# Expert outputs added to the output rows in HBM by indirect transfers, in place of a gather-and-combine stage

**Profile.** The page is one execution under the profiler, slowest core; times in us unless marked ns, Lnnn a source line. Parts: engine busy times, 40 slices in busy tenths (PEclk is TensorE's granted clock), DMA queues, the critical chain, the costliest instruction groups (busy, mean ns, idle before and its releaser), DMA issues. The chain is left out here.

```text
span 1328.1 us, 17913 instructions
## 1 busy us (share of the span) xinstructions
PE 993.5 (75%) x5373; PEld 777.4 (59%) x5374; DVE 806.4 (61%) x1641; ACT 558.3 (42%) x862; POOL 477.1 (36%) x404
## 2 busy tenths in 40 slices
PE   6959949863776948999999997405169999999920
PEld 2547737641444736666676675304159999999820
DVE  1656855637994428999999995878643333333213
ACT  1338952115773325556555562101044444445400
POOL 6020015420001143554555551544624334344245
PEclk9969979985996979999999999755579999999965
DMA  9213000000000163453453420011243322232034
GB/s 329 104 56 122 0 1 0 0 0 0 0 0 13 47 92 55 49 71 55 51 71 51 56 36 1 0 64 60 83 131 109 81 83 86 88 106 86 13 98 138
DMA packets 57117, 82.53 MB, mean 62 GB/s; under 512 B 7706, under 2 KB 48435, under 8 KB 54643
## 3 DMA queue, kind: packets, MB, share of 16 engines
q1 hardware_dynamic: 52724, 70.23, 23.2%
q0 software_dynamic: 4352, 11.81, 2.8%
HBM read 60.78 MB, written 21.23 MB: 62 GB/s over the span
## 5 line engine op out<-in xcount | busy, mean ns | idle before, releaser
L1248 PE MATMUL ps<-s_exp_and_cauchy,s_value_blocks 128*128 128x282 f32 x576 | 158.4, 412 | 2.6 <-issue 2.6
L1354 DVE TENSOR_REDUCE s_chunk_sums<-s_exp_and_cauchy 128x141 f32<-128x1128 f32 x64 | 152.5, 2385 | 0.0
L1772 POOL TENSOR_TENSOR s_hidden_low<-s_hidden,s_hidden_high 128x360 fp32r<-128x360 f32 x64 | 78.1, 1224 | 169.0 <-ACT s_hidden_high L1875 169.0
L1216 POOL TENSOR_TENSOR s_value_blocks<-s_values,s_head_sum 128x1024 f32<-128x1024 f32 x32 | 75.5, 2359 | 156.5 <-PE ps L1280 151.2
L1874 ACT ACTIVATE s_hidden<-ps 128x360 f32<-128x360 f32 x128 | 60.5, 473 | 139.1 <-PE ps L1738 137.6
L1248 PEld LDWEIGHTS ps<-s_exp_and_cauchy,s_value_blocks 128*128 128x128 f32 x576 | 102.2, 189 | 24.7 <-issue 3.2
L1738 PE MATMUL ps<-s_w_high,s_hidden_low 128*120 128x256 f32 x384 | 107.7, 280 | 0.0
L1738 PE MATMUL ps<-s_w_low,s_hidden_high 128*120 128x256 f32 x384 | 107.5, 280 | 0.0
L1738 PE MATMUL ps<-s_w_high,s_hidden_high 128*120 128x256 f32 x384 | 107.5, 280 | 0.0
L1738 PE MATMUL ps<-s_xT_high,expert_w_high 128*128 128x360 f32 x256 | 90.8, 355 | 11.4 <-ACT s_hidden_high L1875 10.1
L1236 PE MATMUL ps<-qT,s_key_blocks 128*128 (+1 forms) x576 | 82.8, 301 | 10.1 <-POOL s_key_blocks L1207 10.1
(11 more groups left out here) (285 smaller groups left out, 2376.9 us busy)
## 6 DMA issues: line engine op xcount, KB each, us to landing
s_values<-values SPq DMA_DIRECT2D x128, 128.0 KB, 4.1
expert_w<-in_w_dram SPq DMA_DIRECT2D x16, 1024.0 KB, 6.2
expert_rows<-zero_rows SPq DMA_DIRECT2D x8, 720.0 KB, 9.1
s_rows<-expert_rows SPq DMA_DIRECT2D x8, 720.0 KB
expert_outputs<-s_out SPq DMA_DIRECT2D x16, 360.0 KB, 3.1
patches<-in_patches_dram SPq DMA_DIRECT2D x2, 1536.0 KB, 12.2
values<-s_v SPq DMA_DIRECT2D x6, 384.0 KB, 2.5
out_dram<-s_y SPq DMA_DIRECT2D x6, 384.0 KB, 2.8
```

What stands on the lines that cost most here:

```text
L1216: nc.gpsimd.tensor_tensor(vb[:, n, 0:NKC - 1, :], v8[:, slot, 0:NKC - 1, cols], same_head, ALU.mult).then_inc(vb_ready, 1)
L1248: nc.tensor.matmul(o_pw, vb[:, n, j, :], pw[:, n, j, :], start=(j == 0), stop=(j == NKC - 1), skip_group_check=True)
L1354: return nc.vector.tensor_reduce(zs[:, n, cols], pw[:, n, 0:NKC - 1, cols].rearrange("p j l -> p l j"), AX.X, ALU.add)
L1772: raw.tensor_tensor(hidl[:, f, cols], hid[:, r % RING, :], hidh[:, f, cols].bitcast(F32), ALU.subtract).then_inc(low_ready[r % 2], 1)
```

**Old kernel.**

- time, median of 3 runs: 1330.64 us (1328.92 to 1331.72)
- profiled execution, its own time: 1329.84 us
- span of its trace: 1328.1 us
- TensorE busy, share of the span: 75%
- VectorE busy: 61%
- ScalarE busy: 42%
- GpSimd busy: 36%

**Task.**

```python
def _L1_ffn_ref(x, router_w, w1, w2):        # x is the layernorm of h; 8 experts, top 2
    logits = xf @ router_w.T
    probs = jax.nn.softmax(logits, axis=-1)
    k_probs, k_idx = jax.lax.top_k(probs, K)
    k_probs = k_probs / jnp.sum(k_probs, axis=-1, keepdims=True)
    flat_e = k_idx.reshape(-1)
    onehot = jax.nn.one_hot(flat_e, E, dtype=jnp.int32)
    rank = jnp.take_along_axis(jnp.cumsum(onehot, axis=0) - 1, flat_e[:, None], axis=1)[:, 0]
    keep = rank < capacity
    slot = jnp.minimum(rank, capacity - 1)
    dispatched = jnp.where(keep[:, None], xf[token_id], 0.0)
    buf = jnp.zeros((E, capacity, H), x.dtype).at[flat_e, slot].add(dispatched)
    h = jax.nn.silu(jnp.einsum('ech,ehf->ecf', buf, w1))
    out_buf = jnp.einsum('ecf,efh->ech', h, w2)
    pair_out = out_buf[flat_e, slot] * keep[:, None].astype(x.dtype)
    combined = jnp.sum(pair_out.reshape(N, K, H) * k_probs[..., None], axis=1)
    return combined.reshape(B, T, H) + x
...
    h = h + _L1_ffn_ref(_layernorm(h, axis=-1), ...)
```

**Change tried.** The stage `combine` is removed, and with it the table `expert_outputs`. Each scattered row is 4 values longer (1040 bytes in place of 1024): the token's index, its two pair weights and its first expert. Empty slots carry the index of a spare row behind the output, so the output has 720 rows more, filled with zeros in the scan stage. `route` stores the residual H to the output chunk by chunk. In `experts`, VectorE works out for each expert the weight and the output row of each slot by five small instructions, scales each output block as it leaves PSUM, and GpSimd adds the block to the output in HBM by an indirect transfer that accumulates; the output tile is free again when all six adds of the expert have landed.

```diff
+META = 4
+RW = D + META
+OUT_ROWS = NP + CAPP
...
-            nc.gpsimd.memset(k.zeros[:], 0.0).then_inc(zeroed, 1)
+            nc.gpsimd.memset(k.zeros[:, :, 0:D], 0.0).then_inc(zeroed, 1)
...
+            sp.dma_start(k.zeros[:, :, D:RW], k.dram["unfilled"]).then_inc(marked, 16)
             sp.wait_ge(zeroed, 1)
+            sp.wait_ge(marked, 16)
+            sp.dma_start(k.out[NP:OUT_ROWS, :].rearrange("(t r) d -> r t d", r=CR), k.zeros[:, :, 0:D]).then_inc(k.zero_filled, 16)
             for e in range(E):
                 sp.dma_start(k.slots_dram[CAPP * e:CAPP * e + CAPP, :].rearrange("(t r) d -> r t d", r=CR),
                              k.zeros[:]).then_inc(k.zero_filled, 16)
...
-        xs = sb("x", [P, RS, TC, D])
+        xs = sb("x", [P, RS, TC, RW])
...
+            out = k.out[0:NP, :].rearrange("(t p) d -> p t d", p=P)
             with sp.Fori(0, NCH // RS) as i:
                 for p in range(RS):
+                    u = RS * i + p
+                    sp.wait_ge(residual, u + 1)
+                    k.passed(sp)
+                    sp.dma_start(out[:, ds(TC * u, TC), :], k.H[:, ds(TC * u, TC), :]).then_inc(h_stored, 16)
 
                     sp.wait_ge(scattered[p], 32 * TC * i + 32 * TC)
                     sp.sem_inc(xs_free, 1)
...
+            sp.wait_ge(h_stored, 16 * NCH)
...
-                    nc.vector.tensor_scalar(xs[:, p, j, :], k.H[:, ds(TC * u + j, 1), :], mean[:, p, j:j + 1],
+                    nc.vector.tensor_scalar(xs[:, p, j, 0:D], k.H[:, ds(TC * u + j, 1), :], mean[:, p, j:j + 1],
                                             rstd_of[:, p, j:j + 1], ALU.subtract, ALU.mult).then_inc(xs_ready, 1)
+                s(nc.vector.tensor_copy(xs[:, p, :, D], token[:, ds(TC * u, TC)]))
                 dve.wait_ge(xs_ready, TC * u + TC)
-                s(nc.vector.tensor_tensor(h, h, xs[:, p], ALU.add))
+                nc.vector.tensor_tensor(h, h, xs[:, p, :, 0:D], ALU.add).then_inc(residual, 1)
                 s.end()
...
                 own = pair[:, tiles, :].rearrange("p t j -> p j t")
-                s(nc.vector.tensor_tensor(k.prob[:, :, tiles], k.prob[:, :, tiles], keep[:], ALU.mult))
+                s(nc.vector.tensor_copy(xs[:, p, :, D + 1:D + 3].rearrange("p t j -> p j t"), prob[:]))
                 s(nc.vector.tensor_tensor(trash[:], slot[:], own, ALU.subtract))
-                s(nc.vector.tensor_copy(k.source[:, tiles, :].rearrange("p t j -> p j t"), slot[:]))
+                s(nc.vector.tensor_copy(xs[:, p, :, D + 3], which[:, 0, :]))
                 s.wait()
...
-        rows = k.sb(c, "s10_rows", [CR, 2, CT, D])
+        rows = k.sb(c, "s10_rows", [CR, 2, CT, RW])
+        ids = k.sb(c, "s10_expert_less_8", [P, E])
+        first, of_first, of_second = (k.sb(c, f"s10_{n}", [CR, 2, CT]) for n in ("is_first", "of_first", "of_second"))
+        weight, target = k.sb(c, "s10_pair_weight", [CR, 2, CT]), k.sb(c, "s10_out_row", [CR, 2, CT], I32)
...
             def period(e, n, weights, more_rows):
                 if more_rows:
                     sp.wait_ge(turned, 4 * e + 4)
+                    k.passed(sp)
+                    sp.wait_ge(meta, e + 1)
+                    k.passed(sp)
                     load_rows(e + 2, n)
                 if weights:
 
@@ -1788,11 +1810,10 @@
                     sp.dma_start(w1[:], k.dram["w1"][:, ds(e + 1, 1)]).then_inc(w1_in, 16)
                     sp.wait_ge(w2_low, e + 1)
                     sp.dma_start(w2[:], k.dram["w2"][:, ds(e + 1, 1)]).then_inc(w2_in, 16)
-                for half in range(2):
-                    sp.wait_ge(out_ready, CT * e + 3 * half + 3 + 2)
-                    dst = k.outs_dram[ds(CAPP * e + 3 * CR * half, 3 * CR), :].rearrange("(t r) d -> r t d", r=CR)
-                    sp.dma_start(dst, out[:, 3 * half:3 * half + 3]).then_inc(stored[half], 16)
-
+                sp.wait_ge(added, 16 * CT * e + 16 * CT)
+                sp.sem_inc(out_free, 1)
...
+            nc.vector.sem_inc(out_free, 1)
+            dve.wait_ge(ids_in, 16)
+
+            def pair_weights(i, n):
+
+                e = 2 * i + n
+                s = Steps(dve, msteps, e, 3)
+                dve.wait_ge(r_in[n], 16 * i + 16)
+                s(nc.vector.tensor_tensor(first[:, n], rows[:, n, :, D + 3], ids[0:CR, ds(e, 1)].to_broadcast([CR, CT]),
+                                          ALU.is_equal))
+                nc.vector.tensor_copy(target[:, n], rows[:, n, :, D])
+                s.wait()
+                s(nc.vector.tensor_tensor(of_first[:, n], first[:, n], rows[:, n, :, D + 1], ALU.mult))
+                s(nc.vector.scalar_tensor_tensor(of_second[:, n], first[:, n], 1.0, rows[:, n, :, D + 2], ALU.subtract, ALU.mult))
+                s.wait()
+                nc.vector.tensor_tensor(weight[:, n], of_first[:, n], of_second[:, n], ALU.subtract).then_inc(meta, 1)
+                s.end()
 
             def turned_rows(i, n, b):
                 e, m = 2 * i + n, b // 2
@@ -1902,8 +1936,9 @@
                 if not old:
                     for b in range(4):
                         turned_rows(*new, b)
+                    pair_weights(*new)
                     return
-                e = 2 * old[0] + old[1]
+                e, n = 2 * old[0] + old[1], old[1]
                 for r in range(NH):
                     if r % 2 == 1:
                         hidden_low(dve, nc.vector, e, r)
@@ -1912,11 +1947,14 @@
                     if r == 3:
                         dve.wait_ge(w2_high, e + 1)
                         nc.vector.tensor_tensor(w2l[:], w2[:], w2h[:].bitcast(F32), ALU.subtract).then_inc(w2_low, 1)
+                dve.wait_ge(meta, e + 1)
+                dve.wait_ge(out_free, e + 1)
                 for t in range(CT):
-                    if t % 3 == 0:
-                        dve.wait_ge(stored[t // 3], 16 * e + 16)
                     dve.wait_ge(y_ready, CT * e + CT + t + 1)
-                    nc.vector.tensor_copy(out[:, t, :], ps[0:CR, 4 + t % 2, 0:D]).then_inc(out_ready, 1)
+                    nc.vector.tensor_scalar(out[:, t, :], ps[0:CR, 4 + t % 2, 0:D], weight[:, n, t:t + 1], None,
+                                            ALU.mult).then_inc(out_ready, 1)
+                if new:
+                    pair_weights(*new)
 
...
+                pool.wait_ge(out_free, e + 1)
+                for t in range(CT):
+                    pool.wait_ge(out_ready, CT * e + t + 1 + 2)
+                    k.passed(nc.gpsimd)
+                    nc.gpsimd.indirect_dma_start(
+                        k.out, bass.IndirectOffsetOnAxis(ap=target[:, old[1], t:t + 1], axis=0),
+                        out[:, t, :], None, compute_op=ALU.add).then_inc(added, 16)
 
             overlapped(pool, E, 2, step)
-def combine(k):
-    nc = k.nc
-    with stage(k) as c:
-        g = k.sb(c, "s11_rows", [P, NCH, TC, 2, D])
-        y = k.sb(c, "s11_y", [P, 2, TC, D])
-        mixed, done = k.sem("s11_mixed"), k.sem("s11_done")
-        got = [k.sem(f"s11_got{n}") for n in range(NCH)]
-        stored = [k.sem(f"s11_stored{n}") for n in range(2)]
-        block = c.enter_context(nc.Block())
-        @block.gpsimd
-        def _(pool):
-            for n in range(NCH):
-                for t in range(TC):
-                    for j in range(2):
-                        at = TC * n + t
-                        nc.gpsimd.indirect_dma_start(
-                            g[:, n, t, j, :], None, k.outs_dram,
-                            bass.IndirectOffsetOnAxis(ap=k.source[:, at, j:j + 1], axis=0)).then_inc(got[n], 16)
-        @block.vector
-        def _(dve):
-            for n in range(NCH):
-                dve.wait_ge(got[n], 32 * TC)
-                if n >= 2:
-                    dve.wait_ge(stored[n % 2], 16 * (n // 2))
-                for j in range(TC):
-                    t = TC * n + j
-                    nc.vector.scalar_tensor_tensor(y[:, n % 2, j, :], g[:, n, j, 0, :], k.prob[:, 0, t:t + 1],
-                                                   k.H[:, t, :], ALU.mult, ALU.add).then_inc(mixed, 1)
-                dve.wait_ge(mixed, TC * n + TC)
-                for j in range(TC):
-                    t = TC * n + j
-                    nc.vector.scalar_tensor_tensor(y[:, n % 2, j, :], g[:, n, j, 1, :], k.prob[:, 1, t:t + 1],
-                                                   y[:, n % 2, j, :], ALU.mult, ALU.add).then_inc(done, 1)
-        @block.sync
-        def _(sp):
-            out = k.out.rearrange("(t p) d -> p t d", p=P)
-            for n in range(NCH):
-                sp.wait_ge(done, TC * n + TC)
-                sp.dma_start(out[:, TC * n:TC * n + TC, :], y[:, n % 2]).then_inc(stored[n % 2], 16)
-            for n in range(2):
-                sp.wait_ge(stored[n], 16 * (NCH // 2))
+            pool.wait_ge(added, 16 * CT * E)
...
+    g["token"] = np.ascontiguousarray(token)
+    unfilled = np.zeros((CR, CT, META), np.float32)
```

(81 more changed lines are left out.)

**Forecast.** TensorE was taken to set each expert's 36.3 us, VectorE the pace in `route`, with nothing overlapping behind the experts. Sum: 1330.6 - 58.8 + 6.5 + 1 + 1.5 = 1280.8, so 1281 us; range 1273 to 1297 us.

**After the run.** Faster: a run takes 3.7% less time than it did.

The changed kernel took 1280.73 us (median of 4 runs, 1279.57 to 1282.21) against 1331.03 us before; the ratio is 0.9625 (95% interval 0.9609 to 0.9642), 50.3 us less. The profiled execution took 1280.01 us, its span is 1278.2 us, 49.9 us shorter than the span before.

What follows compares the result with a forecast made beforehand.

Steps and rivals of the forecast that it cites:

- What the removal takes off: Behind the experts: the chain of barrier, 36 gathers, landing, last sums and store, 58.8 us, all taken off.
- What comes back at the end: Behind the last block: one accumulating transfer, its landing and closing are put back, about 6.5 us in all.
- The landing of 4.5: Last add's landing, estimated at 4.5 us because a gather's was 3.0 and an add must also read its destination.
- The closing: End of the kernel: 0.7 of the 3.5 us that follow the last sum is put back for closing.
- What the experts' stage pays: In `experts`: 1 us expected, for the small weight instructions ahead of the first expert.
- six adds fit between the blocks: In `experts`: GpSimd's six issues of 1.25 us per expert fit between output blocks.
- 2.65 us apart: In `experts`: spacing of the 48 copies out of PSUM within an expert, from idle time (107.0 / 48) and the copy.
- The room for the adds' landing: In `experts`: the adds have some 20 us to land before VectorE needs the tile again.
- What `route` pays: In `route`: one more small instruction per chunk, 1040-byte rows and stores of H may cost 1.5 us.
- The slower outcome: In `experts`: serial row adds, 10 us per block, about 61 us per expert, ending near 1460 us; slower given 0.06.

**Why the time fell by 50 us, and where the forecast was right by two errors.**

**Main cause.** The removed stage stood alone behind the last expert: 36 gathers issued by GpSimd one every 1.28 us, then a landing, sums and a store, 58.8 us from the end of the last copy out of PSUM to the end of the span. With half of the gathers and all else kept, the kernel before took 1306.87 us in place of 1330.84, so the gathers' issuing set its length: about 45 of the 58.8 us, the rest being the last store's landing and the barrier ahead of it, and the landing, sums and store behind. The changed kernel does that work under the experts' matmuls: in a stretch of 17 us of output blocks GpSimd is busy 13.30 us in place of 4.66 and TensorE 16.98 us in both. Behind the last block 9.6 us are left. With all adds left out the last block left PSUM at the same time within 0.2 us and the kernel took 8.5 us less, nearly all of it in that tail. With TensorE made to wait for each expert's adds it took 1336.33 us, slower than the kernel before, though it had the same adds and no gathers: TensorE waited 38.2 us and was busy for 17.8 us more at the lower clock. So the place of the adds makes the gain, not a smaller amount of work.

**What the removal takes off.** The forecast took 58.8 us off. That was right, and the trace before had shown it in full: nothing else ran there.

**What comes back at the end.** The forecast put 6.5 us there (issue 1.3, landing 4.5, closing 0.7); 9.6 were measured, and this term was wrong in its parts. There are 0.9 us from the scaling to the issue, 3.8 from the start of the issue to the landing, and 4.9 of closing. The landing of 4.5 was an estimate worked up from the 3.0 of a gather, and the gather's 3.0 counts from the start of its issue, so adding the issue counted it twice. The closing was off by 4.2. Its 0.7 was read off a kernel whose GpSimd had issued its last transfer 8 us before the end, under the last sums and the store. With the last expert's adds left out the span ended 0.8 us after the last scaling; without GpSimd's final wait the traced span was 2.1 us shorter. Both fit a closing of GpSimd's own that starts when it has nothing left to wait for; what it consists of stays open.

**What the experts' stage pays.** The forecast put 1 us there for the weight instructions. The stage, from its first load of rows to the last block, took 303.4 us before and 302.3 after. This does not show that the instructions are free. TensorE ran the stage's first hidden matmuls at half clock, for 4.4 us before and 3.1 after, and in two variants of the changed kernel, with plain writes in place of the adds and with the last expert's adds left out, for 6.2 and 6.3 us, and there the stage took 303.6 and 303.8. The cost is too small to be told apart from that. That six adds fit between the blocks was right, though back to back they start every 1.9 us and not every 1.25, the figure carried over from the gathers; plain writes in their place start every 1.3. The blocks were read as 2.65 us apart, all the idle time before the copies divided by 48; they are 2.83 apart, as the idle time before an expert's first copy is shorter than before the others, and nothing in the sum used it. The room for the adds' landing, some 20 us, was right: 20.8 from the last issue. By the Trainium skill, "DMA: Bandwidth & Descriptors", section "Rules for kernel authors", a transfer should be issued early and waited for late so that its fixed setup cost overlaps with compute; the trace agrees, with 3.9 us of landing and no wait for it.

**What `route` pays.** The forecast put 1.5 us there, for the added instruction, longer rows and the stores of H. From the first scatter to the next stage's first load of rows the changed kernel takes 0.9 us more (59.07 and 59.97): 0.5 more between the first and the last scatter, and 0.4 for the small load of the expert numbers that SyncE issues ahead of the rows, which the forecast had not named. So 0.9 us were paid, and the shorter stretch behind them hid them.

**The sum.** 1280.8 was forecast and 1280.73 measured, but by errors that cancel: 3.1 us too little at the end, and 3.3 too much ahead of it (2.5 charged, while the last copy came 0.8 earlier, 0.6 of it present at the first scatter already). That the two met within 0.1 us is luck: the four executions of the changed kernel alone lie 2.6 us apart.

**The slower outcome.** The forecast feared that the queues do each row's read, add and write one after the other, 10 us for a block. An adding block lands in 3.9 us from its issue, at worst 4.2 in the changed kernel, and blocks issued back to back every 1.9 us land alike. The Trainium skill, "DMA: Bandwidth & Descriptors", section "Rules for kernel authors", says that an accumulate reads its destination and writes it later with nothing holding the bytes in between, so that another write that lands in between is lost. The kernel respects that: blocks of one expert that are under way together go to different rows, and each expert's adds start only after the earlier expert's have landed. No run here tried adds to the same rows that overlap.

**What to carry to other kernels.**

A stage that stands alone at the end, and is as long as its transfers take to issue on an otherwise idle engine, can give back most of its length (here 49.2 of 58.8 us) when the transfers can be issued as each piece of work leaves a stage that TensorE limits. Check that they land before the buffer is needed again (here 3.9 us against 20.8 from the last issue). Put no wait of the busy engine on those transfers: 5.5 us of pause per expert cost 8 us each, because the clock fell too. When the last work moves to another engine, take its closing time from a row in which that engine is the last one busy, and count a landing from the start of the issue.

**What the hardware showed that was not expected.**

- Adding is dearer than writing for the same 120 rows of 1024 bytes: 1.60 us of GpSimd against 0.99, landing in 3.9 us against 2.6, and 144 packets against 48. The Trainium skill, "Perfetto Trace Analysis", section "DMA Instruction — SWDGE (GPSIMD)", says that the profile's end of such an instruction is the end of descriptor generation and not of the data movement; the traces agree, with 1.60 us of instruction and 3.9 to the landing.
- In the three traces of kernels in which GpSimd waits for its last transfer at the end, the span ends 4.9 us after that landing; without the wait, it ends 5.1 us after GpSimd's last instruction. With GpSimd's part done long before, the end came 0.8 us after VectorE's last instruction. At barriers inside the program it was 4.0 to 4.1 us from the landing that GpSimd waited for to the next stage's first transfer, and 1.7 us from the landing of SyncE's last store to the first gather where GpSimd had been idle for 21.5 us.
- After pauses of 5.5 us TensorE's granted clock was 0.50 when the matmuls resumed, and the seven pauses of 38.2 us in all cost 17.8 us more of TensorE's busy time.
- Behind an idle time of 25 us at the start of the experts' stage, the matmuls ran at half clock for 3.1 us in the changed kernel, 4.4 in the kernel before and 6.2 with plain writes in place of adds. From its first load of rows to the last block the stage took 302.3, 303.4 and 303.6 us: differences as large as the small costs that one would like to read from single traces.
